# Two banks for the weight product, one exponential for the compressed scores, and twelve gate/up tiles kept on chip

### What is the reference?

```python
# attention: q, k_sw, v_sw, and keys ck compressed 16 to 1
c_out  = attend(c_scores, valid, sink, ck)           # softmax over 128 compressed keys
sw_out = attend(50 * tanh(sw_scores / 50), window_512, sink, v_sw)
inter  = einsum('btgf,gfi->btgi', c_out + sw_out, Wg)
att    = inter.reshape(b, t, G * INTER) @ Wo
# feed-forward, weights to -1/0/1, activations to 8 bits
g, u = split(bitlinear(xn, w_gate_up)); h = silu(g) * u
out  = x + att + bitlinear(h, w_down)                # needs max|h| of a row, mean|w_down|
```

### Which lines change?

In the attention stage the product alternates between two PSUM banks, and the weighted sums use one bank instead of two. VectorE adds the negated maximum to the compressed scores and writes them to SBUF; ScalarE then takes one exponential of all of them, and VectorE sums. The products move in TensorE's and ScalarE's order.

```diff
-    po = ps4.enter_context(nc.psum_tensor("po", [128, 2 * 512], F32))
-    pw = ps4.enter_context(nc.psum_tensor("pw", [128, 512], F32))
+    po = ps4.enter_context(nc.psum_tensor("po", [128, 512], F32))
+    pw = [ps4.enter_context(nc.psum_tensor(f"pw{i}", [128, 512], F32)) for i in range(2)]
...
-                if k == 2:
-                    t.wait_ge(s_sw, 3 * h + 1)
-                elif h:
-                    t.wait_ge(s_sw, 3 * h)
+                if h or k:
+                    t.wait_ge(s_sw, 3 * h + k)
...
-                if k:
-                    t.wait_ge(s_we, k)
+                if k >= 2:
+                    t.wait_ge(s_we, k - 1)
                 for i in range(16):
-                    mm = t.matmul(pw[:, 0:256],
+                    mm = t.matmul(pw[k % 2][:, 0:256],
...
                     weighted(h - 1, 0)
-                    weighted(h - 1, 1)
+                    product(k + 2)
                 t.wait_ge(s_th, 5 * h + 1)
                 scores(h, 1, psS[1])
                 if h:
-                    product(k + 2)
+                    weighted(h - 1, 1)
+                    product(k + 3)
+                t.wait_ge(s_ec, h + 1)
+                scores(h, 2, psS[0])
+                if h:
                     weighted(h - 1, 2)
-                t.wait_ge(s_cexp, h + 1)
-                scores(h, 2, psS[0])
-                if h:
-                    product(k + 3)
+                    product(k + 4)
                     t.wait_ge(s_th, 5 * h + 2)
                     weighted_c(h - 1, psS[1])
...
-                for j in range(QT):
-                    mm = a.activation(e_c[:, 128 * j:128 * (j + 1)],
-                                      psS[0][:, 128 * j:128 * (j + 1)], AF.Exp,
-                                      bias=nm_c[p][:, j:j + 1],
-                                      accum_out=cs_c[:, 8 * h + j:8 * h + j + 1])
-                mm.then_inc(s_cexp, 1)
+                a.activation(e_c[:], e_c[:], AF.Exp).then_inc(s_cexp, 1)
...
+                v.tensor_tensor(heads(e_c[:], 8), heads(psS[0][:], 8),
+                                nm_c[p][:].unsqueeze(2).broadcast_to([128, 8, 128]),
+                                op=ALU.add).then_inc(s_ec, 1)
                 mask(h, 0, s_m0)
+                if h:
+                    scale_sw(h - 1, 0)
                 normalise_c(h)
```

```diff
+    NRES = 12
+    F0 = NF - NRES
+    hres = _sb(es, nc, "hres", [128, NRES * TL])
+    wd_order = list(range(F0 // 4, 16)) + list(range(F0 // 4)) + list(range(16, 64))
+    f_order = list(range(F0, NF)) + list(range(F0))
+    FS = 50
...
-            for f in range(NF):
+            for f in range(F0):
                 for k in down_tiles(f):
...
+                if f == FS - 1:
+                    v.wait_ge(s_wda, 64)
+                    scale_sums(v, mv, NSUM, NSUM + 64)
+                elif f == FS:
+                    scale_values(v, mv, s_st2, pu[(FS + 1) % 2], float(C * F2), 2)
...
-            for f in range(NF):
+            for f in range(F0):
                 if f >= NHQ:
-                    g.wait_ge(s_hr, f - NHQ + 1)
-                elif f < 2:
-                    g.wait_ge(s_rp2, f + 1)
+                    g.wait_ge(s_hr, NRES + f - NHQ + 1)
                 g.dma_start(out=hq[f % NHQ][:], in_=h_spill[128 * f:128 * (f + 1), :]
...
-            for k in range(2):
-                t.wait_ge(s_dg2, QT * (k + 1))
-                for j in range(QT):
-                    mm = t.matmul(pd[1 + k][:, 128 * j:128 * (j + 1)], onesq[:],
-                                  diag2[QT * k + j], start=True, stop=True)
-                mm.then_inc(s_rp2, 1)
-            t.wait_ge(s_rc2, 2)
+            t.wait_ge(s_dg2, QT)
+            for j in range(QT):
+                mm = t.matmul(pd[1][:, 128 * j:128 * (j + 1)], onesq[:], diag2[j],
+                              start=True, stop=True)
+            mm.then_inc(s_rp2, 1)
+            t.wait_ge(s_rc2, 1)
...
+            v.reciprocal(r2rep[:], sx2rep[:]).then_inc(s_r2, 1)
...
+                x = xres[cc % 2]
+                v.tensor_tensor(x[:], x[:], atres[cc % 2][:].bitcast(BF16),
+                                op=ALU.add).then_inc(s_xa, 1)
```

More of the change, by code:

```diff
@@ L900, in weighted @@
                     for i in range(5):
-                        mm = t.matmul(po[:, 512 * b + NVA * jj:512 * b + NVA * (jj + 1)],
+                        mm = t.matmul(po[:, NVA * jj:NVA * (jj + 1)],
                                       p_sw[h % 2][:, 1024 * i + 128 * j:
@@ L971, in _ @@
                 if h:
-                    product(k + 4)
+                    product(k + 5)
                 t.wait_ge(s_th, 5 * h + 3)
@@ L975, in _ @@
                 if h:
-                    product(k + 5)
+                    product(k + 6)
                     turn_out(h - 1)
-                    product(k + 6)
                     t.wait_ge(s_cb, h)
@@ L1036, in _ @@
                 window(h, 0)
+                if h:
+                    product(k + 1)
                 compressed(h)
                 if h:
-                    product(k + 1)
+                    product(k + 2)
                 window(h, 1)
+                pp_sum_a(a, tiles.pop(0))
                 if h:
-                    product(k + 2)
+                    product(k + 3)
                 window(h, 2)
                 if h:
-                    product(k + 3)
                     product(k + 4)
-                window(h, 3)
                 pp_sum_a(a, tiles.pop(0))
@@ L1050, in _ @@
                     product(k + 5)
+                window(h, 3)
+                if h:
                     product(k + 6)
                 window(h, 4)
-                pp_sum_a(a, tiles.pop(0))
                 if h:
@@ L1065, in normalise_c @@
                 v.wait_ge(s_cexp, h + 1)
-                av.inc(v.tensor_tensor(d_c[:], cs_c[:, 8 * h:8 * (h + 1)], es_c[h % 2][:],
-                                       op=ALU.add))
+                av.inc(v.reduce_sum(cs_c[:], heads(e_c[:], 8), axis=AX.X))
+                v.wait_ge(s_av, av.n)
+                av.inc(v.tensor_tensor(d_c[:], cs_c[:], es_c[h % 2][:], op=ALU.add))
                 v.wait_ge(s_av, av.n)
@@ L1123, in _ @@
                                 ALU.max, ALU.mult).then_inc(s_nmc, 1)
+                v.wait_ge(s_nmc, h + 1)
+                v.tensor_tensor(heads(e_c[:], 8), heads(psS[0][:], 8),
+                                nm_c[p][:].unsqueeze(2).broadcast_to([128, 8, 128]),
+                                op=ALU.add).then_inc(s_ec, 1)
                 mask(h, 0, s_m0)
+                if h:
+                    scale_sw(h - 1, 0)
                 normalise_c(h)
                 if h:
-                    for k in range(3):
-                        scale_sw(h - 1, k)
+                    scale_sw(h - 1, 1)
+                    scale_sw(h - 1, 2)
                     combine(h - 1)
@@ L1256, in _program, with wd_load @@
     mxh = _sb(es, nc, "mxh", [128, TL])
+    NRES = 12
+    F0 = NF - NRES
+    hres = _sb(es, nc, "hres", [128, NRES * TL])
+    hresb = hres[:].bitcast(BF16)
+    wd_f = [_sb(es, nc, f"wdf{i}", [128, 2048]) for i in range(2)]
+    s_wdf = [sem(f"s_wdf{i}") for i in range(3)]
+    wd_order = list(range(F0 // 4, 16)) + list(range(F0 // 4)) + list(range(16, 64))
+    f_order = list(range(F0, NF)) + list(range(F0))
+    def wd_load(s, n, buf):
+        k = wd_order[n]
+        s.dma_start(out=buf[:], in_=dram["wd"][128 * k:128 * (k + 1), :]
+                    ).then_inc(s_wdf[n % 3], 16)
+    s_mv, s_st2 = sem("s_mv"), sem("s_st2")
+    mv = Chain(s_mv)
+    FS = 50
     ph8 = es.enter_context(ExitStack())
@@ L1262, in _program @@
     k1r4 = k1r[:].rearrange("p (j c t) -> p j c t", j=QT, c=NCH)
-    wd_s = [_sb(ph8, nc, f"wds{i}", [128, 2048]) for i in range(NDS)]
+    wd_s = wd_f
     wd_dump = _sb(ph8, nc, "wd_dump", [128, 2048], BF16)
@@ L1291, in _ @@
                             ).then_inc(s_wgf[k % NWF], 16)
+            s.wait_ge(s_wda, 64)
+            for n in range(2):
+                wd_load(s, n, wd_f[n])
         @block.gpsimd
         def _(g):
-            for f in range(NF):
+            for f in range(F0):
                 for k in down_tiles(f):
@@ L1304, in _ @@
             for i in range(NHS):
-                g.wait_ge(s_sh[i], 16 * len(range(i, NF, NHS)))
+                g.wait_ge(s_sh[i], 16 * len(range(i, F0, NHS)))
         @block.tensor
@@ L1315, in _ @@
             for f in range(NF):
+                if f == FS + 1:
+                    t.wait_ge(s_ub, f - 1)
+                    t.wait_ge(s_mv, 4)
+                    t.matmul(pu[f % 2][:, 0:2], onesq[:], ppfin[:, 2:4], start=True,
+                             stop=True).then_inc(s_st2, 1)
                 for up in range(2):
@@ L1318, in _ @@
                     t.wait_ge(s_wq, k + 1)
+                    if f == FS + 1 and up:
+                        t.wait_ge(s_mv, 5)
                     if f >= 2:
@@ L1407, in _program @@
     NHQ, NDF, NDT = 4, 3, 3
```

(75 more changed lines are left out.)

52 lines of the change are left out of this document (22 added, 30 removed).

### What did one profiled run look like?

One profiled execution on the slowest core, in us unless ns is written; L12 is line 12 of the kernel. 1 busy time (PEld: TensorE's weight loads), 2 busy tenths in 40 slices (PEclk: granted clock), 3 DMA queues, 4 the chain that ended last, 5 costly groups with the idle time before them and its releaser, 6 DMA issues. The chain is left out here.

```text
span 2499.8 us, 32180 instructions; the slowest of 8 cores (2474.2 to 2499.8 us)
## 1 busy us (share of the span) xinstructions
PE 2009.8 (80%) x11820; PEld 1100.2 (44%) x11820; DVE 1453.9 (58%) x1544; ACT 839.5 (34%) x1252; POOL 215.8 (9%) x336
## 2 busy tenths in 40 slices
PE   0143645587777789899999999999999677899997
PEld 0133333466666674344444444444444333344443
DVE  4687278344445342376666666666666577654452
ACT  2356435565656552123333333333111244000000
POOL 0000000000000000001110101010000122211110
PEclk9966877798999899999999999999999899899998
DMA  7999664878787857688888888888553699755451
GB/s 238 294 299 297 168 158 129 188 201 183 199 184 198 192 146 281 240 287 286 294 287 296 291 293 289 295 287 283 196 188 115 213 310 328 246 220 211 177 196 69
DMA packets 95196, 578.20 MB, mean 231 GB/s; under 512 B 11330, under 2 KB 11586, under 8 KB 38338
## 3 DMA queue, kind: packets, MB, share of 16 engines
q1 hardware_dynamic: 42514, 298.25, 34.4%
q0 software_dynamic: 45616, 231.76, 32.7%
q10 hardware_dynamic: 6912, 46.14, 5.2%
HBM read 581.35 MB, written 50.33 MB: 253 GB/s over the span
## 5 line engine op out<-in xcount | busy, mean ns | idle before, releaser
L1325 PE MATMUL pg<-k1r,wgut 128*128 128x512 bf16 x2048 | 453.3, 379 | 0.0
L1325 PE MATMUL pu<-k1r,wgut 128*128 128x512 bf16 x2048 | 452.5, 379 | 0.0
L1502 PE MATMUL pd<-k,wdt 128*128 128x512 bf16 x1536 | 337.1, 383 | 10.2 <-DVE hq L1576 6.0
L917 PE MATMUL pw<-wob,wg_b 128*128 128x256 bf16 x2048 | 259.5, 283 | 103.7 <-ACT wcb L1026 64.5
L1325 PEld LDWEIGHTS pg<-k1r,wgut 128*128 128x128 bf16 x2048 | 200.7, 98 | 241.9 <-issue 1.1
L1325 PEld LDWEIGHTS pu<-k1r,wgut 128*128 128x128 bf16 x2048 | 200.3, 98 | 241.7
L917 PEld LDWEIGHTS pw<-wob,wg_b 128*128 128x128 bf16 x2048 | 198.5, 101 | 148.1 <-issue 120.5
L1341 ACT ACTIVATE gst<-hst 128x1024 f32<-128x1024 f32 x64 | 67.6, 1056 | 575.0 <-DVE hst L1397 575.0
L203 DVE TENSOR_REDUCE ppcol<-ppv 128x1 f32<-128x2048 f32 x88 | 198.8, 2280 | 105.3 <-DMA ppv<-wgu 105.3
L1502 PEld LDWEIGHTS pd<-k,wdt 128*128 128x128 bf16 x1536 | 151.4, 99 | 195.8 <-issue 18.0
L311 PE MATMUL tp<-identb,xntm 128*128 128x128 bf16 x256 | 30.5, 307 | 187.6 <-ACT xnT L386 104.8
(11 more groups left out here) (207 smaller groups left out, 2202.6 us busy)
## 6 DMA issues: line engine op xcount, KB each, us to landing
wguf<-wgu SPq DMA_DIRECT2D x128, 1024.0 KB, 6.9
ppv<-wgu SPq DMA_DIRECT2D x88, 1024.0 KB, 9.5
wds<-wd POOLq DMA_DIRECT2D x64, 1024.0 KB, 8.6
wdf<-wd SPq DMA_DIRECT2D x64, 1024.0 KB, 8.2
ppa<-wgu ACTq DMA_DIRECT2D x40, 1024.0 KB, 11.9
wob<-wo POOLq DMA_DIRECT2D x32, 1024.0 KB, 11.9
h_spill<-hst POOLq DMA_DIRECT2D x64, 512.0 KB, 4.3
hq<-h_spill POOLq DMA_DIRECT2D x64, 512.0 KB, 6.9
```

The source lines that it names most:

```text
L917: mm = t.matmul(pw[:, 0:256], wg_b[ft][:, 128 * i:128 * (i + 1)], wo_b[un % 2][:, 256 * i:256 * (i + 1)], start=i == 0, stop=i == 15)
L1325: mm = t.matmul(heads(bank[:, 512 * th:512 * (th + 1)], 4), wgu_t[k % NWT][:, 128 * c:128 * (c + 1)], k1r4[:, 4 * th:4 * (th + 1), c, :], ...
L1502: mm = t.matmul(pd[cc % 4][:, 512 * th:512 * (th + 1)], wd_t[k % NDT][:, 128 * fl:128 * (fl + 1)], k2[f][:, 512 * th:512 * (th + 1)], star ...
```

### What were the times without the change?

| what | value |
|---|---|
| time, median of 3 runs | 2507.43 us (2505.06 to 2508.14) |
| profiled execution | 2501.37 us |
| span of its slowest core | 2499.8 us |
| TensorE busy | 2009.8 us (80%) |
| VectorE busy | 1453.9 us (58%) |
| ScalarE busy | 839.5 us (34%) |

### What was predicted before the run?

The prediction took attention to be bounded by TensorE's order of work. Its gains, 32 + 11 + 15 + 1 = 59 us, all on the path, gave 2448 us, with a range of 2420 to 2480 us.

### What happened to the run time?

Run time went down by 2.8%.

The kernel takes 2435.69 us (median, 2432.02 to 2436.19) where the kernel before takes 2506.24 us beside it: a ratio of 0.9716, with a 95% interval from 0.9699 to 0.9733. The span of the slowest core falls from 2499.8 to 2430.5 us.

What follows compares the result with a forecast made beforehand.

Steps and rivals of the forecast that it cites:

- Attention, 32 us forecast: Attention stage: two product banks remove the 64.5 us wait for ScalarE's copies; half counted as gain, 32 us.
- Half of it turns into waits for transfers: Attention stage: a faster head needs the same bytes sooner, so part of the 64.5 us becomes DMA wait; 32 us remain gained.
- The turn to the down stage: Gate/up to down: resident tiles remove VectorE's 8.01 us wait for the first spilled tile, the scale chain shortens; 11 us gained.
- The loop over the tiles: Down loop: twelve of 64 tiles not loaded, four fetched ahead, 11 us; with weight buffers filled in idle transfer time, 15 us.
- The end: Last tile: the earlier residual addition ends it one operation sooner, 1 us gained.
- The other side: Attention: VectorE's added work and single output bank cost 15 heads 45 us, down returns only 20: 2532 us; slower given 0.05.

### Why was the prediction right in direction and range, and which terms were off?

I forecast 2448 us from four terms; 2435.69 was measured. That the two lie so close is partly luck: attention gave 23 us more than I forecast, the loop 8 and the turn 2 less, and the mechanism that I gave for attention was not the one at work.

**Attention, 32 us forecast, 55.3 measured: this is the main cause of the result, and its mechanism was wrong.** I held that a second PSUM bank removes TensorE's wait of 64.5 us for ScalarE's copies, and that half would return as waits for weights. With the attention part alone put into the kernel before, the stage fell from 490.2 to 434.9 us, so the place was right. But with the second bank taken away again the stage took 441.4 us, with the eight exponentials put back 438.5, and with both taken away 447.0; two runs of the same attention code differed by 4.5 (434.9 and 439.4). What carries about 43 of the 55 us is the order of work in the queues of TensorE, ScalarE and VectorE, with the copies close behind their products, the partial sums early and the scaling ahead of the normalisation. I read that order as a means for the two named parts; it was the change. ScalarE's order and that of the other two engines only work together: with ScalarE's order of before in the changed kernel the stage took 496.9 us, and with only a better ScalarE order in the kernel before it took 483.5. There the wait for the copies fell from 64.5 to 11.2 us, but that for VectorE's scaling rose from 10.9 to 37.3 and that for the tiles of Wg from 27.4 to 36.4. How much is due to TensorE's and how much to VectorE's order was not separated.

The queues hold to program order: in the kernel before, a copy of 0.37 us started at 744.36, after a partial sum that began at 742.72, though its product (1.91 us from 740.70) was done. The Trainium skill says the same (TensorE: Matmul & The Clock Gate, "Architectural detail: the array is 16× 32×32, not 1× 128×128"): ScalarE and VectorE are strict first-in, first-out; the trace agrees.

**"Half of it turns into waits for transfers" failed.** The waits for the two weights went from 38.7 us (27.4 + 11.3) to 51.8 (39.2 + 12.6), 13 us more and not 32 (53.3 and 58.0 in the two other runs of this attention code). In the same 30 us window the DMA share rose from 0.76 to 0.90, so there was room. Over the stage (500 to 860 us) it rose from 0.79 to 0.93, and little room is left. What I missed is that the change also moved the transfers: with only ScalarE's partial sums put back behind the fourth and fifth window, the next load was issued beside two others, the wait for the tiles of Wo (`wob`) rose from 12.6 to 40.9 us, and the stage took 470.0. In the kernel before the sums stood there too, and that wait was 11.3 us; that its heads of 27.4 us were slow enough to hide the crowding is argued, not tested. The Trainium skill (Trainium Kernel Development and Optimization, "Key Constraints") says that transfers issued from different engines run on the same 16 DMA engines; the longer landings where they were issued together (15.4 us instead of 7.9 for ScalarE's) fit it.

**The turn to the down stage, 11 us forecast, 9.0 measured.** The mechanism was right: the first tile no longer waits for a load, and the first down matmul comes 14.25 instead of 21.54 us after the transposes.

**The loop over the tiles, 15 us forecast, 6.7 measured.** I credited twelve loads saved and four fetched ahead. But all twelve resident tiles come first, and meanwhile only four tile buffers and three weight buffers can fill. In the changed kernel the DMA share is 0.57 and 0.45 from 1892 to 1932 us, and 0.94 between 1952 and 1972. With the resident tiles spread over the loop it took 140.7 us instead of 147.7, so lost transfer time is about 7 us of the 8 missing; the last one stays open.

**The end, 1 us forecast, 2.4 measured; and a cost that I left out, 2.0 us.** One of three operations behind the last matmul is gone, 1.23 us; the rest of the 2.4 was not traced. The output scale is now a reciprocal of a tile of 128x1024, which took 6.55 us on VectorE between the loop and the first output tile. The way from the last matmul of the loop to the first of the other twelve tiles grew from 7.6 to 11.9 us in the mean of the cores; the matmuls of the twelve then took 2.2 us less, which leaves the 2.0. The rest stands with the means of the cores: 55.3 + 9.0 + 6.7 + 2.4 - 2.0 is 71.4 us, and 2.0 are lost at the start, where nothing was changed; the mean span fell by 69.3.

**The other side, 2532 us**, supposed that the additions on VectorE and the single bank for the weighted sums cost 15 heads 3 us each, 45 us. VectorE did more in the same 30 us (22.83 us busy for 13.80), and TensorE's waits for it did grow, but only from 10.9 to 14.1 us for the scaling and from 0.9 to 4.5 us for the compressed weights over the whole stage; ordinary heads became some 4 us shorter.

### What carries over to other kernels?

When an engine waits for another's small operation, look in the timeline at what stands ahead of that operation in its queue, before adding a buffer: here the right order in three queues was worth about 43 us and the second bank at most 6.5, while in a mismatched order the same bank was worth 71. Moving an operation also moves the load that follows it, so read the issue times of all queues around the new place. Work that needs no load is best spread among work that does, or the transfers stand still while it runs.

### What did the runs show of the hardware?

A reciprocal of 128x1024 f32 took 6547 ns on VectorE, where a multiplication of the same shape took about 1222. The Trainium skill (VectorE: DVE Perf Modes, "First, the fixed hardware budget") says that the reciprocal is an iterative divide with a repeat count of 8; the ratio here is 5.4, and no run here shows the repeat count itself. And a wait can cost more than its length: in the changed kernel with ScalarE's order of before, a product took 3.57 us after a wait of 3.83 us for its weights, where products usually take 1.91. TensorE had been busy for 0.21 us from 704 to 708 us, and from 708 to 712 its granted clock was 0.50 (1.2 GHz, the lower of its two levels), for 1.00 from 696 to 703. The mean product matmul of that kernel took 291 ns, for 283 in the changed one.

```profile
700.44 1.91 PE L915 MATMUL pw<-wob,wg_b 128*128 128x256 bf16 x16
...
708.04 3.57 PE L915 MATMUL pw<-wob,wg_b 128*128 128x256 bf16 x16 [3.83 <-DMA wob<-wo]
```
